# Decoder layer on one core: attention keys transposed on VectorE in 32 by 32 squares, scores over strips of 32 partitions

## The diff under test

The TensorE transposes of the keys and the copies behind them are gone. VectorE transposes each square of 32 by 32 of the keys in place of it, straight from the loaded keys to `keysT`, and TensorE forms the scores as sums over 16 blocks of 32 channels, with four strips of 32 partitions (32 keys of each group of 125) and two sequences, so 128 products a pair. For this the queries are copied four times, to each strip, by ScalarE, one pair ahead. Each pair's keys are loaded in three units of four key groups, in a ring of six units. The residual rows of a pair are loaded straight from `acc`, ahead of its keys, and the scratch array is gone. The evacuations of `x2T` and of two thirds of the probabilities move from VectorE to ScalarE. The first pair's loads, queries and first transposes are placed in the end of the mixer.

```diff
-            def load_keys(n, u):
-                for q in range(2):
-                    for lo, hi in ((0, 112), (112, KP)):
-                        sp.dma_start(keys[lo:hi, u, q].rearrange("p j d -> p (j d)"),
-                                     A["context"][n * 4 + 2 * u + q, lo:hi, :]).then_inc(keys_loaded[u], 16)
+            def load_unit(unit):
+                u, r = unit // KR, unit % KR
+                src = A["context"][2 * u:2 * u + 2, :, r * UNIT:(r + 1) * UNIT]
+                for lo, hi in ((0, 112), (112, KP)):
+                    sp.dma_start(piece(unit)[lo:hi], src[:, lo:hi, :].rearrange("q p n -> p q n")
+                                 ).then_inc(unit_loaded[slot_of(unit)], 16)
...
+            def load_x1(u):
+                at_least(sp, s["z2_done"], u - 1)
+                at_least(sp, s["q_tr"], u - 1)
+                lo, hi = 2 * LEN * u, 2 * LEN * (u + 1)
+                sp.wait_ge(s["x1_set"], (hi - 1) // P + 1)
...
+            for u in range(PAIRS):
+                if 1 <= u < PAIRS - 1:
+                    load_x1(u + 1)
+                    for r in range(KR):
+                        sp.wait_ge(s["v_mm"], KR * (u - 1) + r + 1)
+                        load_unit(KR * (u + 1) + r)
+                if u >= 2:
+                    store(u - 2)
...
+            def queries(u, blocks):
+                act.wait_ge(s["q_tr"], u + 1)
+                at_least(act, s["s_mm"], 2 * u)
...
+                src = turn.rearrange("p (k t) -> p k t", k=KT)
+                for c in blocks:
+                    for row in range(4):
+                        last = a(qT[SQ * row:SQ * (row + 1), :, c, :], src[SQ * c:SQ * (c + 1)], ACT.Copy)
+                if 3 in blocks:
+                    last.then_inc(s["q_set"], 1)
...
+            for u in range(PAIRS):
+                if u >= 1:
+                    x2_evac(u - 1)
+                probs_exp(u)
+                if u >= 1:
+                    router_exp(u - 1)
+                if u + 1 < PAIRS:
+                    queries(u + 1, (0, 1))
+                probs_evac(u, 1)
+                probs_evac(u, 2)
+                if u + 1 < PAIRS:
+                    queries(u + 1, (2, 3))
...
+            def keys_part(u, r, half):
+                wait_unit(dve, KR * u + r)
+                at_least(dve, s["s_mm"], 2 * (u - 1) + half + 1)
+                for q in range(2):
+                    v.transpose(
+                        keysT[:, q, 8 * half:8 * half + 8, KB * r:KB * (r + 1), :].rearrange("p b j i -> p j b i"),
+                        piece(KR * u + r)[:, q, :].rearrange("p (j h b i) -> p h j b i", j=KB, h=2, i=SQ)[:, half]
+                    ).then_inc(s["kT_set"], 1)
...
+                if following:
+                    keys_part(u + 1, 0, 0)
+                if u < PAIRS:
+                    score_max(u)
+                if u >= 1:
+                    route_logits(u - 1)
+                if following:
+                    keys_part(u + 1, 0, 1)
+                if u < PAIRS:
+                    probs_evac(u)
+                if u >= 1:
+                    route(u - 1)
+                if following:
+                    keys_part(u + 1, 1, 0)
+                    keys_part(u + 1, 1, 1)
+                if u >= 1:
+                    hw_evac(u - 1)
+                if following:
+                    keys_part(u + 1, 2, 0)
+                    keys_part(u + 1, 2, 1)
+                if u < PAIRS:
+                    norm2_sum(u)
...
+            def score(u):
+                pe.wait_ge(s["q_set"], u + 1)
...
+                for b in range(NB):
+                    if b == 0:
+                        pe.wait_ge(s["kT_set"], 12 * u + 10)
+                    elif b == NB // 2:
+                        pe.wait_ge(s["kT_set"], 12 * u + 12)
+                    for row in range(4):
+                        lo, n = SQ * row, min(SQ, KP - SQ * row)
+                        for q in range(2):
+                            last = mm(scores[PAD * q:PAD * (q + 1), row, :].rearrange("p (j i) -> p j i", i=SQ)[:, :, 0:n],
+                                      qT[lo:lo + SQ, b // 4, b % 4, PAD * q:PAD * (q + 1)],
+                                      keysT[lo:lo + SQ, q, b, :, 0:n], start=(b == 0), stop=(b == NB - 1))
+                    if b % 8 == 7:
+                        last.then_inc(s["s_mm"], 1)
...
+            for u in range(PAIRS):
+                score(u)
+                if u >= 1:
+                    turn_x2(u - 1)
+                if u + 1 < PAIRS:
+                    turn_queries(u + 1)
+                if u >= 1:
+                    feed_forward(u - 1)
+                for r in range(KR):
+                    turn_probs(u, r)
+                values(u, 0)
+                values(u, 1)
+                if u >= 1:
+                    turn_hw(u - 1)
+                values(u, 2)
+                if u >= 1:
+                    lora(u - 1)
```

More of the change, by code:

```diff
@@ L36 @@
 KJ, KP = 12, 125
+KR, KB = 3, 4
+RING = 6
+UNIT = KB * DM
+SQ, NB = 32, 16
+LOWEST = -3.0e38
 EXP, RANK = 8, 16
@@ L141, in layer_kernel @@
         z3 = sb("z3", [P, 2, DM], f32, att)
-        hw = sb("hw", [P, P], f32, att)
-        hwT = sb("hwT", [P, P], f32, att)
-        smalls = {n: sb("s_" + n, [P, k], f32, att) for n, k in dict(
+        hw = x2T[:, 1, :]
+        hwT = x2T[:, 0, :]
+        widths = dict(
             nmax=1, esum=1, rsum=1, mv2=2, var2=1, rstd2=1, mv3=2, var3=1, rstd3=1,
             lg=8, nlm=1, le=8, lsum=1, lr=1, pr=8, v1=1, k1=8, km1=1, oh1=8, p2=8, v2=1, k2=8, km2=1,
-            sel=8, top=8, tsum=1, tr=1, wgt=8, st2=6, st3=6).items()}
-        S = {k: v[:] for k, v in smalls.items()}
+            sel=8, top=8, tsum=1, tr=1, wgt=8, st2=6, st3=6)
+        smalls = sb("smalls", [P, sum(widths.values())], f32, att)
+        S, at = {}, 0
+        for n, k in widths.items():
+            S[n], at = smalls[:, at:at + k], at + k
         att.close()
@@ L156, in layer_kernel @@
         ob = bank[:, 6:8, :]
-        scores = bank[:, 0:3, 0:KEYS // 3]
-        kt_bank = [bank[:, 3, :], bank[:, 4, :]]
+        scores = bank[:, 0:4, 0:KJ * SQ]
+        turn = bank[:, 4, :]
         pv = bank[:, 5, :]
@@ L184, in layer_kernel @@
         cs_loaded = [sem(f"cs_loaded{i}") for i in range(4)]
-        keys_loaded = [sem(f"keys_loaded{i}") for i in range(2)]
+        unit_loaded = [sem(f"unit_loaded{i}") for i in range(RING)]
         x_loaded = [sem(f"x_loaded{i}") for i in range(2)]
@@ L218, in real, with slot_of, piece, wait_unit @@
             return ap.rearrange("p (b i) -> p b i", b=SEQS)[:, :, 0:LEN]
+        def slot_of(unit):
+            return unit % RING
+        def piece(unit):
+            slot = slot_of(unit)
+            return ring_a[:, slot] if slot < KR else ring_b[:, slot - KR]
+        def wait_unit(eng, unit):
+            eng.wait_ge(unit_loaded[slot_of(unit)], 32 * (unit // RING + 1) + 16)
+        def x1_pieces(u):
+            return sum(1 + ((2 * u + q) * LEN // P != ((2 * u + q + 1) * LEN - 1) // P) for q in range(2))
+        def x1_landed(u):
+            return 16 * sum(x1_pieces(k) for k in range(u % 2, u + 1, 2))
+        def at_least(eng, semaphore, value):
+            if value > 0:
+                eng.wait_ge(semaphore, value)
         block = ctx.enter_context(nc.Block())
@@ L225, in over_groups @@
                 body(g)
[L228 to L233, removed]
         @block.sync
@@ L316, in store @@
-            def store(n, u):
-                wait(sp, s["out_ready"], 2, n, u + 1)
-                for q in range(2):
-                    sp.dma_start(A["out"][bass.ds(n * 4 * LEN + (2 * u + q) * LEN, LEN), :],
+            def load_unit(unit):
[4 more added lines that the diff above has]
+                                 ).then_inc(unit_loaded[slot_of(unit)], 16)
+                if unit < RING:
+                    sp.dma_start(piece(unit)[KP:P], src[:, 0:P - KP, :].rearrange("q p n -> p q n")
+                                 ).then_inc(unit_loaded[slot_of(unit)], 16)
@@ L328, in _ @@
-            load_keys(0, 1)
-            sp.wait_ge(s["x1_set"], 1)
+            load_unit(2)
             sp.wait_ge(s["x1p_zero"], 1)
[L332 to L337, removed]
+            load_x1(0)
@@ L339, in _ @@
+            load_x1(1)
             sp.wait_ge(s["outb_done"], GROUPS * TT)
             sp.wait_ge(s["sum_done"], GROUPS * TT)
+            for unit in range(KR, RING):
+                load_unit(unit)
             for dst, src in ((wbT[:], A["w_base"].rearrange("p (k n) -> p k n", k=KT)),
@@ L345, in _ @@
                 sp.dma_start(dst, src).then_inc(s["ffn_loaded"], 16)
[L346 to L362, removed]
+            for u in range(PAIRS):
[6 more added lines that the diff above has]
+                    store(u - 2)
+            for u in range(PAIRS - 2, PAIRS):
+                store(u)
             for i in range(2):
@@ L472, in _, with rstd2, rstd3 @@
```

(258 more changed lines are left out.)

222 lines of the change are left out of this document (91 added, 131 removed).

## The computation

```python
x = _layernorm(x + mixer(x))
# cross-attention; key: (16, 1500, 512), query: (16, 56, 512), keys are the values too
a = jnp.einsum('bqd,bkd->bqk', query, key)
e = jax.nn.softmax(a, axis=-1)
c = jnp.einsum('bqk,bkd->bqd', e, key)
x = _layernorm(x + c)
# feed-forward: base product + bias, and LoRA rows weighted by the top two of eight experts
x = _layernorm(x + ffn(x))
```

## Baseline

| | |
|---|---|
| time, median of 3 | 1634.92 us |
| profiled execution, its own time | 1639.22 us |
| its span | 1637.5 us |
| granted TensorE clock, mean | 0.982 |
| busy: PE / PEld | 1568.4 us (96%) / 1250.9 us (76%) |
| busy: VectorE / ScalarE / GpSimd | 1045.2 us (64%) / 722.5 us (44%) / 640.6 us (39%) |

### Its profile

One profiled execution on the slowest core, in us unless ns is written; L12 is line 12 of the kernel. 1 busy time (PEld: TensorE's weight loads), 2 busy tenths in 40 slices (PEclk: granted clock), 3 DMA queues, 4 the chain that ended last, 5 costly groups with the idle time before them and its releaser, 6 DMA issues. The chain is left out here.

```text
span 1637.5 us, 23853 instructions
## 1 busy us (share of the span) xinstructions
PE 1568.4 (96%) x9596; PEld 1250.9 (76%) x9596; DVE 1045.2 (64%) x1279; ACT 722.5 (44%) x947; POOL 640.6 (39%) x395
## 2 busy tenths in 40 slices
PE   5999999999999999999999999999975999999996
PEld 4888888989898888889898988888864455554443
DVE  5785875678487847757784877577465245444544
ACT  5664635545563646355364636454531122222120
POOL 5464534535454745346364536454451000000000
PEclk9999999999999999999999999999987899999998
DMA  4421212213121222122122213122159166667600
GB/s 142 122 89 58 78 59 75 72 43 88 59 72 59 88 65 65 59 75 78 36 89 59 86 45 97 57 66 70 38 130 220 67 156 162 162 162 153 162 16 11
DMA packets 50397, 142.93 MB, mean 87 GB/s; under 512 B 9248, under 2 KB 9376, under 8 KB 48160
## 3 DMA queue, kind: packets, MB, share of 16 engines
q1 hardware_dynamic: 50288, 141.41, 31.9%
HBM read 137.03 MB, written 4.13 MB: 86 GB/s over the span
## 5 line engine op out<-in xcount | busy, mean ns | idle before, releaser
L1104 PE MATMUL bank<-h_hi,w_hi 128*128 128x448 f32 x1152 | 338.0, 375 | 3.7 <-DVE conv L753 3.7
L1104 PE MATMUL bank<-h_lo,w_hi 128*128 128x448 f32 x1152 | 327.7, 366 | 0.0
L1104 PE MATMUL bank<-h_hi,w_lo 128*128 128x448 f32 x1152 | 327.1, 365 | 0.0
L753 DVE SCALAR_TENSOR_TENSOR conv<-bank,conv_w,conv 128x880 f32<-128x880 f32 (+2 forms) x240 | 268.0, 1117 | 79.3 <-ACT conv L552 73.6
L416 POOL TENSOR_TENSOR y_lo<-yg,y_hi 128x896 fp32r<-128x896 f32 x64 | 135.9, 2123 | 348.2 <-DVE mixw L816 202.2
L1104 PEld LDWEIGHTS bank<-h_hi,w_lo 128*128 128x128 f32 x1152 | 216.7, 188 | 17.1
L1104 PEld LDWEIGHTS bank<-h_lo,w_hi 128*128 128x128 f32 x1152 | 216.7, 188 | 16.9
L1104 PEld LDWEIGHTS bank<-h_hi,w_hi 128*128 128x128 f32 x1152 | 208.1, 188 | 25.5 <-DVE conv L753 4.6
L400 POOL TENSOR_TENSOR w_lo<-w_raw,w_hi 128x512 fp32r<-128x512 f32 x144 | 195.2, 1358 | 72.7 <-ACT w_hi L518 36.4
L432 POOL TENSOR_TENSOR mixw<-decay,cbm 64x896 f32<-64x896 f32 x64 | 154.7, 2417 | 164.2 <-ACT decay L612 92.5
L794 DVE TENSOR_TENSOR hd_dt<-bank,dt_j 128x512 f32<-128x512 f32 x128 | 82.4, 686 | 177.9 <-PE bank L1134 177.8
(11 more groups left out here) (159 smaller groups left out, 2283.9 us busy)
## 6 DMA issues: line engine op xcount, KB each, us to landing
keys<-in_context SPq DMA_DIRECT2D x16, 2688.0 KB
w_raw<-in_w_in SPq DMA_DIRECT2D x144, 256.0 KB, 2.9
decay<-cs_scratch SPq DMA_DIRECT2D x128, 196.0 KB
wo_raw<-in_w_out SPq DMA_DIRECT2D x64, 256.0 KB, 2.7
keys<-in_context SPq DMA_DIRECT2D x16, 312.0 KB
acc<-in_x SPq DMA_DIRECT2D x1, 1792.0 KB, 8.5
x_scratch<-acc SPq DMA_DIRECT2D x7, 256.0 KB, 25.9
out<-z SPq DMA_DIRECT2D x16, 112.0 KB
```

Source lines behind the costliest of these rows:

```text
L753: v.scalar_tensor_tensor(out=dst[:, :, sh:LEN], in0=src[:, :, 0:LEN - sh], scalar=conv_w[:, bass.ds(col, 1), TAPS - 1 - sh], in1=dst[:, :, ...
L1104: last = mm(place, w[:, k * P:(k + 1) * P], x[:, k, half * HALF:(half + 1) * HALF], start=(k == 0 and i == 0), stop=(k == KT - 1 and i == 2))
```

## Measured

| | before | after |
|---|---|---|
| time, median | 1634.94 us (4 runs) | 1572.39 us (4 runs, 1569.91 to 1573.82) |
| profiled execution, its own time / span | 1639.22 / 1637.5 us | 1573.82 / 1572.1 us |
| granted TensorE clock, mean | 0.982 | 0.969 |
| busy: PE / PEld | 1568.4 / 1250.9 us | 1474.5 / 1203.7 us |
| busy: VectorE / ScalarE | 1045.2 / 722.5 us | 1071.5 / 753.5 us |

A forecast was written before the change was run, and what follows sets the result against it. The prediction took TensorE to bound the attention rounds: seven shorter rounds give 60 us and the first pair some 20 us, with issue overhead left in the range; summed as about 77 us less, 1558 us, range 1525 to 1625 us.

The forecast's parts named there:

- TensorE bounds the rounds, and would need 30.0 us without the transposes: Attention rounds: TensorE is never short of work; without 13.5 us of key transposes its round falls from 43.5 to 30.0 us.
- The four strips overlap, and the scores take about 12.3 us a round: New attention scores, 16 blocks of four 32-partition strips: about 12.3 us a round if strips overlap as the query halves do.
- Strips that do not overlap, at 49 us of scores a round: Attention scores without any strip overlap: rounds of about 70 us, kernel about 1800 us; slower was given 0.10.
- VectorE's transposes take 1.1 us each: Twelve key transposes of 1024 elements a round on VectorE: 1.1 us each, 13 us a round, mostly beside other work.
- The first pair sheds about 20 us: First attention pair: loses the 14.0 us wait for residual rows and most of its transposes, some 20 us more gain.
- Rounds of 35 us, since the first unit of keys is asked for only after the sum of the pair before: Attention rounds: a new wait for keys lifts the round to about 35 us; 7 rounds times 8.5 us are 60 us.
- about 8 us after that sum: Each round's first unit of keys, 2.05 MB at 273 GB/s plus start, lands about 8 us after the previous pair's sum.
- The terms named in the forecast, 60 and 20 us: Attention gains: 60 us from seven shorter rounds and some 20 us from the first pair, given as about 77 us.
- Copies of the queries on ScalarE are free: Copying the queries four times in attention falls to ScalarE, which is mostly idle; no time was charged.

## Afterwards

### Why the prediction was right, and where its size was off

**The main cause.** The kernel got faster because TensorE, which bounds the attention, no longer transposes the keys. With these transposes put back beside the new scores the kernel took 1609.26 us, against 1572.39 us without them. Much of what they are worth was lost again to a new wait: with the first unit of the next keys asked for ahead of the residual rows, and nothing else changed, it took 1528.45 us. With the transposes put back TensorE showed no wait for the late load, so the step from 1609.26 to 1528.45 us, 81 us, is what they are worth; 37 us of it were kept and 44 us given back. The rest of the 62.5 us is mostly the shorter first pair, 20 us: with the transposes put back and all else as changed, the kernel was still 29 us faster than the kernel before, which took 1638.34 us when timed beside it.

**TensorE bounds the rounds, and would need 30.0 us without the transposes: right.** Once the load came early, the mean round was 30.9 us, with one gap of 5.4 us in one round and none of note in the others; a round without a gap took 29.7 us.

**The four strips overlap, and the scores take about 12.3 us a round: right, a little high.** They took 10.56 us. It hangs on the order in the program: with the strips one after the other they took 59.62 us, mostly at half the clock, and the kernel 1924.18 us; at the pace of the few products that still ran at full clock they would have taken about 42 us, an estimate. Strips that do not overlap, at 49 us of scores a round, were what the prediction named as the way to a slower kernel; the interleaved order avoids it. The Trainium skill's page "TensorEngine Tiling (Array Packing)", section "Tiling Modes", names eight independent tiles of 32 rows by 64 columns, which is this layout; the 10.56 us agree with an overlap of them.

**VectorE's transposes take 1.1 us each: nearly right.** They took 1.20 us, 14.4 us a round, and most lay beside TensorE's work. The Trainium skill's page "Vector Engine (DVE) Microarchitecture Reference", section 3.8, gives one element a cycle for each lane in a transpose. The trace agrees in kind: 1.2 ns an element in each partition, near the 1.07 ns of an ordinary pass over 512 elements (546 ns).

**The first pair sheds about 20 us: right.** From the last output product to the first value product it was 51.25 us and is 31.26 us. The 14.0 us wait for the residual rows is gone, but TensorE now stands 9.6 us there for VectorE's first transposes, which the forecast had not named. The mixer's end came 2.4 us later.

**Rounds of 35 us, since the first unit of keys is asked for only after the sum of the pair before: the mechanism was right, the term was mis-sized.** The prediction let the unit land about 8 us after that sum, and put the round 5 us above TensorE's own 30.0 us. In the round shown it landed 15.6 us after the sum: 2.2 us for SyncE to issue the residual rows, and 13.4 us from the issue of the unit to its landing, at 224 GB/s with the DMA engines 96% busy. The estimate divided the unit's 2.05 MB by 273 GB/s, a rate from 5.5 us of a round, and took the residual rows for free. At 224 GB/s 13.4 us move about 3.0 MB, so bytes beside the unit's own 2.05 MB moved before it was complete, probably those of the units queued behind it, which no run tells apart.

How 8 us lift a round by 5 us the prediction does not work out, and on the measured chain they do not: TensorE had work until 13.7 us after the sum, and 5.8 us passed from the landing to the transposes of the probabilities, so a landing at 8 us would have left next to no gap. TensorE in fact stood for 4.5 to 8.3 us in each of six rounds, 39.0 us in all, so that this came near the forecast of 5 us for each of seven rounds is partly luck.

What the gaps do to the clock was put at nothing. It fell to 0.50 within them, and the products behind ran slower: the twelve probability transposes took 2.82 us instead of 1.47 us in the round shown, and the 32 records of value products behind them 8.35 us instead of 7.09 us. Without a gap and at full clock seven rounds of 29.7 us are 207.8 us; they took 259.34 us, 39.0 us of it in the gaps, so that some 12 us are left for the slower clock, an estimate. That is most of the miss: a round became 37.05 us, not 35, and the seven rounds gave 45.3 us where about 60 us were forecast. The terms named in the forecast, 60 and 20 us, add up to 80 us; it took 77 us. That was 14 us too hopeful: 1558 us against 1572.39 us, inside the range.

**Copies of the queries on ScalarE are free: right.** They took 75 us in all, and no wait of TensorE for them shows; its gaps end with the exponentials, which had waited, behind the score maximum, for keys.

### What to carry to other kernels

When work is moved off the engine that bounds a loop, ask next what each load of the shorter loop waits for: a load that hangs on the end of the iteration before is free only as long as the iteration is long. Size its landing by the rate over the whole burst, with what is queued with it, not by one fast stretch, and put the piece that the next step needs first ahead of what can wait. A gap can also cost behind its end: here the granted clock fell in it and the next products ran slower. And products over narrow strips of the array overlapped well here only where they alternated between the strips in program order.

### What the runs showed of the hardware that was not expected

- TensorE's clock: with the strips one after the other the granted clock was 1.00 over the first of these products and stood at 0.50 (1.2 GHz) from about 1424 to 1479 us, though TensorE was busy throughout by the profile. With the strips interleaved it was 1.00 over the same products. Behind the slow stretch it went back to 1.00 in the feed-forward's products over 128 partitions (0.54 from 1479 to 1485 us, 1.00 from 1485 us).
- With the residual rows on ScalarE's DMA queue, in loads of at most 112 KB, and the keys alone on SyncE's, TensorE waited for these rows in six rounds, 12.7 us in all and up to 3.6 us: a small load on a queue of its own still came late behind the large ones of the other.
- With the loads so placed TensorE also stood for 11.5 us amid the scores, in six places, for nothing that the profile shows.
